# Layers 2 and 3 of a graph attention network: 40 of 64 blocks in rounded passes, made in twos

**Profile.** One profiled execution on the slowest core, in us unless ns is written; L12 is line 12 of the kernel. 1 busy time (PEld: TensorE's weight loads), 2 busy tenths in 40 slices (PEclk: granted clock), 3 DMA queues, 4 the chain that ended last, 5 costly groups with the idle time before them and its releaser, 6 DMA issues.

```text
span 3384.8 us, 57744 instructions
## 1 busy us (share of the span) xinstructions
PE 3212.6 (95%) x16957; PEld 2459.6 (73%) x16957; DVE 3180.8 (94%) x6666; ACT 1453.8 (43%) x2398; POOL 1676.5 (50%) x1300
## 2 busy tenths in 40 slices
PE   3999999999999799999799999999989999999998
PEld 3999999999999678888556555555545666666665
DVE  7999999999999799999799999999988999999998
ACT  2555555555555410000254444444436444444443
POOL 4021112111211221111298887888868888888876
PEclk8999999999999899999899999999999999999999
DMA  6887888878878244444222222222211222222220
GB/s 231 317 339 301 316 320 324 327 303 310 338 305 329 108 144 154 148 149 146 94 78 89 82 93 78 81 90 81 93 69 63 93 86 85 93 81 90 93 81 31
DMA packets 87531, 561.13 MB, mean 166 GB/s; under 512 B 10384, under 2 KB 11536, under 8 KB 21776
## 3 DMA queue, kind: packets, MB, share of 16 engines
q1 hardware_dynamic: 75840, 541.10, 42.5%
q10 hardware_dynamic: 11472, 17.44, 1.4%
HBM read 474.62 MB, written 71.30 MB: 161 GB/s over the span
## 4 chain that ended last, share of the span: by engine, by line
PE 69%; POOL 17%; issue 10%; DVE 4%; ACT 1%; POOLq 0%; DMA 0%; DVEq 0%; ACTq 0%
PE ps L770 27%; POOL split_lo L364 15%; PE ps L808 13%; PE ps L814 13%; PE ps L824 4%; PE ps L822 4%; PE ps L821 3%; PE ps L680 3%; PE ps L790 1%; DVE Z L872 1%; DVE bits_r L989 1%; POOL xsums L349 1%; POOL rstd L334 1%; PE ps L715 1%; DVE pair L992 0%
## 5 line engine op out<-in xcount | busy, mean ns | idle before, releaser
L364 POOL TENSOR_TENSOR split_lo<-split,split_hi 128x512 fp32r<-128x512 f32 x1024 | 1298.2, 1296 | 284.1 <-ACT split_hi L631 279.8
L814 PE MATMUL ps<-full,y_full 128*128 128x512 f32 x2048 | 1047.6, 593 | 1.9 <-DVE full L992 1.9
L770 PE MATMUL ps<-y,pair 128*128 128x129 f32 x8192 | 971.9, 276 | 0.8 <-DVE pair L992 0.8
L770 PEld LDWEIGHTS ps<-y,pair 128*128 128x128 f32 x8192 | 945.7, 193 | 7.4 <-DVE pair L992 4.4
L631 ACT ACTIVATE split_hi<-split 128x512 fp32r<-128x512 f32 x1024 | 620.6, 628 | 739.1 <-DVE split L992 709.1
L821 PE MATMUL ps<-split_hi,y_split_r 128*128 128x512 f32 x1024 | 811.4, 792 | 0.2 <-POOL y_split_r L376 0.2
L992 DVE SCALAR_TENSOR_TENSOR full<-ps,ccol,mask 128x512 f32<-128x512 f32 x1024 | 762.0, 744 | 30.0 <-PE ps L715 6.4
L992 DVE SCALAR_TENSOR_TENSOR split<-ps,ccol,mask 128x512 f32<-128x512 f32 x1024 | 759.9, 742 | 0.0
L992 DVE SCALAR_TENSOR_TENSOR pair<-w_rows,ccol,mask 128x512 f32<-128x512 f32 x1024 | 719.7, 761 | 3.5
L808 PE MATMUL ps<-bits_r,y_r 128*128 128x512 f32 x2048 | 472.0, 391 | 9.9 <-POOL y_r L372 6.3
L808 PEld LDWEIGHTS ps<-bits_r,y_r 128*128 128x128 f32 x2048 | 383.6, 188 | 92.2 <-POOL y_r L372 10.5
(11 more groups left out here) (110 smaller groups left out, 1971.9 us busy)
## 6 DMA issues: line engine op xcount, KB each, us to landing
adj_in<-in_adj_dram SPq DMA_DIRECT2D x256, 1024.0 KB, 6.4
mask<-mask_scratch SPq DMA_DIRECT2D x192, 1024.0 KB, 4.8
mask_scratch<-mask SPq DMA_DIRECT2D x64, 1024.0 KB, 4.3
X<-Xnew ACTq DMA_DIRECT2D x48, 256.0 KB, 4.1
X<-in_x_dram SPq DMA_DIRECT2D x4, 1024.0 KB, 11.5
out_dram<-Xnew ACTq DMA_DIRECT2D x16, 256.0 KB, 2.0
arows<-in_L_gnn_a_dram ACTq DMA_DIRECT2D x1, 128.0 KB, 6.0
W<-in_L_gnn_W_fc_dram ACTq DMA_DIRECT2D x1, 64.0 KB, 9.9
```

Of the source, the lines that this page charges most:

```text
L364: nc.gpsimd.tensor_tensor(split_lo[:, c % RING, :], split[:, c % RING, :], split_hi[:, c % RING, :].bitcast(F32), ALU.subtract).then_inc(l ...
L770: mm = pe.matmul(sums0(slot)[:, t, 0:VC], pair[:, c % RING, b, t * P:(t + 1) * P], y[:, PB * m + 2 * c + b, :], start=False, stop=end and ...
L814: pe.matmul(to, y_full[:, c, :], full[:, c % RING, :], start=opens, stop=False, skip_group_check=True).then_inc(full_free, 1)
```

**Old kernel.**

- time, median of 3 runs: 3388.83 us (3387.97 to 3392.47)
- profiled execution: 3386.57 us, its span 3384.8 us
- busy: PE, DVE, POOL, ACT: 3212.6, 3180.8, 1676.5, 1453.8 us
- granted PE clock, whole span: 0.981
- layer 2, window 1750 to 2530 us: PE busy 760.91, DVE 763.65, POOL 629.41, ACT 348.44 us
- layer 3, window 2560 to 3385 us: PE busy 811.25, DVE 791.50, POOL 667.32, ACT 389.40 us
- score instruction G (L872) in layer 1, 1250 to 1640 us: 281 ns
- VectorE instruction L1020, 128x128, reads PSUM, layer 2: 343 ns
- GpSimd subtraction of values (L376), 128x256: 783 ns
- other GpSimd work of a superblock in layer 2: power L334, shift L336, sums L349: 1.02, 0.20, 1.33 us
- other TensorE work of a superblock: L790 (eight matmul instructions), L715 (two): 1.16, 0.63 us

**Task.**

```python
# one layer (layer 2 shown; layer 0 has no weights, layer 3 adds elu, layer 1 no leaky_relu)
Wh = h @ W_w + W_b
e = leaky_relu((Wh @ a1)[:, None] + (Wh @ a2)[None, :], negative_slope=0.2)
attention = softmax(where(adj > 0, e, NEG), axis=1)
h_prime = attention @ Wh
x = layernorm(x + h_prime)
```

**Change tried.** In layers 2 and 3 the blocks now come in threes: the first is full, the next two are split, 24 full and 40 split instead of 32 and 32 (6 full and 10 split of each 16). Both split blocks of a three lie side by side, and one ScalarE instruction rounds both and one GpSimd instruction makes both rests; so each has 20 instructions of 128x1024 a superblock where it had 32 of 128x512. The rings hold four full blocks and four pairs. The vectors with which the scores of layers 2 and 3 are computed are copied by ScalarE into PSUM once a layer, and the score instructions read them there. The float32 values of the full blocks are made in four parts, three of them during the first superblock.

```diff
+FULLS = 6
+TWINS = 5
+FULL_RING = 4
+TWIN_RING = 4
...
-        full = sb("full", [P, RING, W], F32)
-        split = sb("split", [P, RING, W], F32)
-        split_hi = sb("split_hi", [P, RING, W], F32R)
-        split_lo = sb("split_lo", [P, RING, W], F32R)
-        y_full = sb("y_full", [P, NC, D], F32)
-        y_split_r = sb("y_split_r", [P, NC, 2, D], F32R)
-        y_split_raw = sb("y_split_raw", [P, 2, 2, D], F32)
+        full = sb("full", [P, FULL_RING, W], F32)
+        split = sb("split", [P, TWIN_RING, 2, W], F32)
+        split_hi = sb("split_hi", [P, TWIN_RING, 2, W], F32R)
+        split_lo = sb("split_lo", [P, TWIN_RING, 2, W], F32R)
+        y_full = sb("y_full", [P, PARTS * FULLS, D], F32)
+        y_split_r = sb("y_split_r", [P, PARTS * TWINS, 2, 2, D], F32R)
+        y_split_raw = sb("y_split_raw", [P, 2, 2, 2, D], F32)
...
+        def twin_block(n):
+
+            return PB * (n // TWINS) + 3 * (n % TWINS) + 1
+
+        def arows_of(l, h):
+
+            return ps[:, 5, D * h:D * (h + 1)] if l > 1 else arows[l][:, h, :]
...
+            pool.sem_inc(low_made, TWIN_RING)
...
-            def low_weights(l, s, c):
-
-                pool.wait_ge(high_made, split_count(l, s, c + 1))
-                nc.gpsimd.tensor_tensor(split_lo[:, c % RING, :], split[:, c % RING, :],
-                                        split_hi[:, c % RING, :].bitcast(F32), ALU.subtract).then_inc(low_made, 1)
+            def low_weights(l, s, n):
+
+                pool.wait_ge(high_made, twin_count(l, s, n + 1))
+                nc.gpsimd.tensor_tensor(split_lo[:, n % TWIN_RING, :, :], split[:, n % TWIN_RING, :, :],
+                                        split_hi[:, n % TWIN_RING, :, :].bitcast(F32), ALU.subtract)\
+                    .then_inc(low_made, 1)
...
+                    n = slice(2 * q, 2 * q + 2)
+                    nc.gpsimd.tensor_tensor(y_split_r[:, n, 1, :, :], y_split_raw[:, q % 2, :, :, :],
+                                            y_split_r[:, n, 0, :, :].bitcast(F32), ALU.subtract).then_inc(y_made, 1)
...
-                for c in range(NC):
-                    low_weights(l, s, c)
-                    if first and c % 2 == 1 and c // 2 + AHEAD < S:
-                        low_values(l, c // 2 + AHEAD)
-                    if c == 2 * CHUNKS - 1 and not first:
+                for n in range(NT):
+                    low_weights(l, s, n)
+                    if first and n % 2 == 0 and n // 2 + AHEAD < NT // 2:
+                        low_values(l, n // 2 + AHEAD)
+                    if n == 2 * TWINS - 1 and not first:
                         norm(l, s - 1)
-                    if c == 3 * CHUNKS and not first and l < LAYERS - 1:
+                    if n == 3 * TWINS and not first and l < LAYERS - 1:
...
+                    raw = y_split_raw[:, q % 2, :, :, :]
+                    for g in range(2):
+                        k = twin_block(2 * q + g)
+                        for h in range(2):
+                            nc.scalar.activation(raw[:, g, h, 0:DL], X[:, k + h, 0:DL], ACT.Identity,
+                                                 scale=vcol[:, k + h:k + h + 1])
+                        last = nc.scalar.activation(raw[:, g, :, DL], vcol[:, k:k + 2], ACT.Copy)
+                    last.then_inc(y_raw_made, 1)
...
+                if l in (1, 2):
+                    act.wait_ge(arows_kept, 3)
+                    nc.scalar.activation(ps[:, 5, 0:2 * D], arows[l + 1][:, :, :].rearrange("p h k -> p (h k)"),
+                                         ACT.Copy).then_inc(arows_laid, 1)
...
+                    if n == 7 and not first and l == LAYERS - 1:
+                        elu(s - 1)
+                    act.wait_ge(split_made, twin_count(l, s, n + 1))
+
+                    act.wait_ge(split_free, twin_count(l, s, n + 1))
+                    nc.scalar.activation(split_hi[:, n % TWIN_RING, :, :], split[:, n % TWIN_RING, :, :], ACT.Copy)\
                         .then_inc(high_made, 1)
-                    if c == 3 and not last:
+                    if n == 2 and not last:
...
+            def superblock2(l, s, first, last):
+
+                to = sumsT(s % 2)
+
+                def full_block(f):
+                    if first and f % FULLS == 0:
+                        pe.wait_ge(y_full_made, (l - 2) * PARTS + f // FULLS + 1)
+                    pe.wait_ge(full_made, full_count(l, s, f + 1))
+                    pe.matmul(to, y_full[:, f, :], full[:, f % FULL_RING, :], start=f == 0, stop=f == NF - 1,
+                              skip_group_check=True).then_inc(full_free, 1)
+
+                def twin_blocks(n):
+                    if first and n % 2 == 0:
+
+                        pe.wait_ge(y_made, y_count(l, n // 2 + 1))
+                    high, low = split_hi[:, n % TWIN_RING, :, :], split_lo[:, n % TWIN_RING, :, :]
+                    pe.wait_ge(high_made, twin_count(l, s, n + 1))
+                    for h in range(2):
+                        for part in range(2):
+                            pe.matmul(to, y_split_r[:, n, part, h, :], high[:, h, :], start=False, stop=False,
+                                      skip_group_check=True)
+                    pe.wait_ge(low_made, TWIN_RING + twin_count(l, s, n + 1))
+                    for h in range(2):
+                        mm = pe.matmul(to, y_split_r[:, n, 0, h, :], low[:, h, :], start=False, stop=False,
+                                       skip_group_check=True)
+                    mm.then_inc(split_free, 1)
+
+                for m in range(PARTS):
+                    for i in range(FULLS):
+                        full_block(FULLS * m + i)
+                        if m == 0 and i == 1 and not first:
+                            natural_sums(l, s - 1)
+                        if i < TWINS:
+                            twin_blocks(TWINS * m + i)
+                        if m == 0 and i == 4 and not last:
+                            spread_w(l, s + 1)
...
+                if t == 0 and l > 1:
+                    dve.wait_ge(arows_laid, l - 1)
                 for h in which or ((0, 1) if l in HAS_S else (1,)):
                     last = nc.vector.scalar_tensor_tensor(
-                        (G, Z)[h][:, t, :], rows, 1.0, arows[l][:, h, :], ALU.mult, ALU.mult,
+                        (G, Z)[h][:, t, :], rows, 1.0, arows_of(l, h), ALU.mult, ALU.mult,
                         accum_out=scores[:, bass.ds(TILES * s + t, 1), h])
...
+                    full_values(0)
+
+            def full_values(m):
+
+                k, f = slice(PB * m, PB * (m + 1), 3), slice(FULLS * m, FULLS * (m + 1))
+                v = vcol[:, k].rearrange("p (k a) -> p k a", a=1)
+                nc.vector.tensor_copy(y_full[:, f, DL:D], v)
+                nc.vector.tensor_tensor(y_full[:, f, 0:DL], X[:, k, 0:DL], v.broadcast_to([P, FULLS, DL]), ALU.mult)\
+                    .then_inc(y_full_made, 1)
...
+                    elif k % 3 == 0:
+                        f = FULLS * m + k // 3
+                        dve.wait_ge(full_free, full_count(l, s, f + 1))
+                        to, made = full[:, f % FULL_RING, :], full_made
                     else:
-
-                        dve.wait_ge(low_made, split_count(l, s, CHUNKS * m) + c + 1)
-                        to, made = split[:, ring, :], split_made
-                    k = 2 * c + b
+                        n, h = TWINS * m + k // 3, k % 3 - 1
+                        if h == 0:
+                            dve.wait_ge(low_made, twin_count(l, s, n + 1))
+                        to, made = split[:, n % TWIN_RING, h, :], split_made if h else None
...
+                        if l > 1 and first and c == CHUNKS // 2 and m + 1 < PARTS:
+                            full_values(m + 1)
```

More of the change, by code:

```diff
@@ L66, in gat4 @@
         ones = sb("ones", [P, P], F32)
-        zeros = sb("zeros", [P, W], BF16)
         Wl = {1: sb("W1", [P, D], F32), 2: sb("W2", [P, D], F32), 3: sb("W3", [P, D], F32)}
@@ L91, in gat4 @@
         xrows = sb("xrows", [P, P], F32)
-        mean = sb("mean", [P, D], F32)
         flag = sb("flag", [P, TILES], F32)
@@ L111, in gat4 @@
             pair = sb("pair", [P, RING, 2, W], F32, stack)
+            zeros = sb("zeros", [P, W], BF16, stack)
+            mean = sb("mean", [P, D], F32, stack)
             w_rows = sb("w_rows", [P, 2, W], F32, stack)
@@ L152, in gat4 @@
         arows_kept = sem("arows_kept")
+        arows_laid = sem("arows_laid")
         bias_scored = sem("bias_scored")
@@ L256, in w_count, with twin_count, full_count @@
             return s_before[l] + s
-        def split_count(l, s, c):
-            return ((l - 2) * S + s) * NC + c
+        NT, NF = PARTS * TWINS, PARTS * FULLS
+        def twin_count(l, s, n):
+            return ((l - 2) * S + s) * NT + n
+        def full_count(l, s, n):
+            return ((l - 2) * S + s) * NF + n
+        def twin_block(n):
+            return PB * (n // TWINS) + 3 * (n % TWINS) + 1
```

(121 more changed lines are left out.)

**Estimate beforehand.** VectorE was taken to pace layer 2, with three engines near 50 us a superblock after the change. Layer 2 saving some 30 us, layer 3 losing 3 and first superblocks 6 gave -21 us: 3368 us, range 3325 to 3402.

**Effect.** The kernel now needs 2.3% more time.

The changed kernel takes 3467.16 us, median of 4 runs (3462.52 to 3474.48), the kernel before 3389.18 us in the same comparison: a ratio of 1.023, 95% interval 1.021 to 1.0251, 78 us slower. The profiled execution took 3474.48 us, its span is 3472.6 us. From the page after: busy time of each engine, then the slices of GpSimd and of TensorE's clock.

A forecast was written before the change was run, and what follows sets the result against it.

The forecast's parts named there:

- The scores: Layer 2: score rows read from PSUM, 0.35 us an instruction instead of 817 ns; eight save VectorE about 3.7 us a superblock.
- GpSimd's instruction: Layers 2 and 3: one GpSimd instruction for 1,024 columns estimated at 2.35 us, from 783 ns for 256 and 1,289 for 512.
- the work foretold, 49.7 us: Layer 2, GpSimd, a superblock: 20 instructions of 2.35 us and 2.7 us of norm and sums.
- the way to slower that was named: GpSimd instruction for two takes twice 1,289 ns: layer 2's superblock 54.3 us, layer 3's 53, whole about 3442; slower given 0.2.
- three engines near 50 leave layer 2 at about 50.5: Layer 2: VectorE 48.8, TensorE near that, GpSimd 49.7 us a superblock, so about 50.5; 15 superblocks save some 30 us.
- its like for layer 3, 51.9: Layer 3: no scores to gain by, ELU instructions wait longer for GpSimd; superblock taken as 51.9 us, 3 us lost.
- the sum: Whole kernel: layer 2's saving, layer 3's loss and the first superblocks' cost together, -21 us, giving 3368 us.
- ELU instructions that wait twice as long: Layer 3, VectorE: ELU instructions reading SBUF wait for GpSimd instructions twice as long, about 1 us more each for two.
- The first superblocks: Each first superblock also rounds 40 blocks of values on GpSimd, some 3 us more each after a shorter start: 6 us.

**Why the prediction failed.**

The forecast was 3368 us, 21 us less; measured were 3467.16, 78 us more, outside the range.

- **The scores.** That VectorE sets layer 2's pace and loses about 4 us a superblock in scores that wait for GpSimd was right. With the score rows in PSUM and nothing else changed, a superblock of layer 2 fell from 52.77 to 51.24 us, where TensorE has no idle time left, and the kernel took 3366.6 us, 22 us less. In the changed kernel the score instruction takes 284 ns instead of 817. The Trainium skill, SBUF — State Buffer, "Who interferes with whom", says that a VectorE instruction with two SBUF inputs contends with a GpSimd instruction that reads SBUF, and that one with at most one such input outside the two-port modes doesn't; by that rule the trace agrees (817 to 284 ns).
- **GpSimd's instruction** was sized rightly: 2.35 us foretold, 2.36 from start to start, 2.39 long. The working is a little loose, a line through 783 and 1,289 ns gives 2.30, and the rows for norm and sums (1.02, 0.20 and 1.33 us) add up to 2.55, not 2.7; but the work foretold, 49.7 us, is what GpSimd had in layer 2 (20 x 2.36 and 2.55 are 49.75). That the instruction takes twice the old 1,289 ns, the way to slower that was named, didn't happen.
- **The step that failed** is "three engines near 50 leave layer 2 at about 50.5" and its like for layer 3, 51.9: a superblock was taken to last about as long as the work of its busiest engine. Measured are 52.36 and 54.97 us. That is 28 us more in layer 2 and 46 in layer 3 over 15 superblocks each. GpSimd's work is 48.4 us in layer 3, but it stood idle for 6.5 us beside it.
- **The main cause** is in what the sum left out: the rings of buffers between the engines are too short for engines that have almost no slack. The diff cuts the full blocks' ring from eight buffers to four, so VectorE may be 12 blocks ahead of TensorE instead of 16, while a pair takes longer on its way (ScalarE 1.06 us and GpSimd 2.36, instead of 0.63 and 1.26 for a block). While VectorE does its finishing work, GpSimd runs dry. It did so before too (four waits of 0.84 to 1.14 us in one such burst of layer 3), but then TensorE had enough in store and was busy for 600 of 600 us, and GpSimd had 40.3 us of subtractions a superblock. Now it has 47.2. And in the rest of the superblock VectorE can't lay up pairs for the next burst, because TensorE, which waits for GpSimd, still holds the full buffers. In the changed kernel VectorE waited 36.9 of 600 us of layer 3 for a full buffer, TensorE 32.5 for GpSimd, and GpSimd 73.1 for rounded pairs.
- **What shows it.** On the kernel with 32 full and 32 split blocks in pairs, a full ring of four took 3507.7 us and one of eight 3402.5: 105 us for that ring alone. In the changed kernel itself, six full buffers and a fifth pair took VectorE's wait for a full buffer away (2.8 us of idle time before full blocks in 600) and gave 20 us (3447.6). Another limit stood right behind: VectorE was now busy for 690 of 700 us in layer 2 and 586 of 600 in layer 3, 4.3 us a superblock of layer 2 lost in two tiny instructions that GpSimd held. So the short lead is what set the changed kernel's pace, but longer rings alone don't bring the forecast back.
- **The rest.** Three measured steps lie between the kernel with the scores alone and the changed one: 32 full and 32 split blocks in pairs, with eight full buffers, +36 us; the full ring cut to four +105; 24 full and 40 split blocks instead of 32 and 32 -40. For the last there are two candidates that no run separates: with one full block in three, four buffers reach over 12 blocks instead of 8, and TensorE has 8 x 0.17 = 1.4 us less work a superblock (the superblocks fell by 1.6 and 1.5). With each GpSimd subtraction cut in two, 3.2 us more work a superblock, the time rose by 60 us to 3527.7: in the changed kernel GpSimd's work does count. How the 100 us that the change costs beside the scores divide between the short lead, GpSimd's load and the instructions that it holds isn't settled.
- **ELU instructions that wait twice as long** were to cost 2 us a superblock. Together the four took 4.04 us before (1,166 + 1,506 + 682 + 681 ns, 2750 to 3300 us) and 4.04 after (1,561 + 415 + 682 + 1,378). The effect is real but depends on what GpSimd is doing at that moment: with the ELU work moved to a busier stretch two of them took 2,850 and 2,614 ns and the kernel 3481.9 us. The Trainium skill, SBUF — State Buffer, "Who interferes with whom", says that the engine that starts first keeps the shared ports for its whole instruction and the other fully blocks; 2.6 us beside a GpSimd instruction of 2.39 agree.
- **The first superblocks** were given 6 us and cost 23.6 in the traces, taken from a layer's last superblock to the end of the next layer's first, two such turns together. GpSimd has 20 x 2.36 + 10 x 1.27 = 59.9 us there instead of 32 x 1.26 + 16 x 0.73 = 52.0, some 8 us each. But with 32 full and 32 split blocks in pairs the two turns were also 8 to 12 us longer than before, with less for GpSimd to do. A term that the sum didn't have shows in the traces: the float32 values of the full blocks, made in one go before the superblock in the kernel before (4.6 us of VectorE), are now made in four parts, three of them while GpSimd runs, and take 10.9 us in layer 2 and 14.4 in layer 3. How much of that reaches the time was not tested.

**What to carry to other kernels.**

Where several engines each come near the time of a stage, the busiest one's work is only a lower bound: ask how far ahead the first engine may run, in microseconds, and whether that covers its longest burst plus the time of one piece on its way through. When pieces are joined into larger ones or rings cut to make room, work out this lead anew in blocks of the order in which the last engine consumes them. When a ring is made longer, look which engine is busy all the time afterwards, and whether it is its own work or a hold that fills it. Try the harmless part of a change by itself: here it held all of the gain.

**What the hardware showed that was not expected.**

- VectorE instructions on 4 numbers a partition, from SBUF to SBUF (TENSOR_SCALAR), took 2.22 and 2.42 us instead of 0.17 and 0.16 when GpSimd's 2.39 us instructions ran without a gap. In the kernel before with only the scores changed the same two took 1.27 and 1.31 us, about the length of a GpSimd instruction there. Not all instructions are held: those that read PSUM, as large or larger, kept their 0.15 to 0.16 and 0.34 us in every run, and a RECIPROCAL on 4 numbers, SBUF to SBUF, kept its 0.18 us in the middle of the same unbroken run of GpSimd.
- A hold can last longer than one GpSimd instruction. In the first superblock of layer 3 of the changed kernel a copy of 6 numbers a partition, 0.17 us at its shortest, took 6.66: it ended when GpSimd, after four instructions in a row, had nothing to do (2592.63 us).

```profile
2586.00 6.66 DVE L1024 COPY y_full<-vcol 128x6 f32<-128x6 f32 x1
```

```profile
2584.37 4.71 POOL L384 TENSOR_TENSOR split_lo<-split,split_hi 128x1024 fp32r<-128x1024 f32 x2
2589.04 1.27 POOL L397 TENSOR_TENSOR y_split_r<-y_split_raw,y_split_r 128x512 fp32r<-128x512 f32 x1
2590.28 2.35 POOL L384 TENSOR_TENSOR split_lo<-split,split_hi 128x1024 fp32r<-128x1024 f32 x1
```

- A kernel can be 3.5% slower without any engine at its limit: with 32 full and 32 split blocks in pairs and four full buffers GpSimd was idle for 202 of 650 us in layer 3, VectorE for 52 before its full blocks, TensorE was busy for 606, and the superblock took 56.48 us.
